# The tail of an attention and feed-forward block: an order of tiles for each engine, and a place for the statistics of each tile

### What is the reference?

```python
def _layernorm(x, axis=-1, eps=1e-05):
    m = jnp.mean(x, axis=axis, keepdims=True)
    v = jnp.var(x, axis=axis, keepdims=True)
    return (x - m) / jnp.sqrt(v + eps)

# attention (x is already normalised)
q = jnp.einsum('bsd,hpd->bhsp', x, q_w) + q_b      # k and v in the same way
scores = jnp.einsum('bhqp,bhkp->bhqk', q, k) / jnp.sqrt(jnp.float32(P))
attn = jax.nn.softmax(scores, axis=2)
ctx = jnp.einsum('bhqk,bhkp->bqhp', attn, v)
concat = ctx.reshape(ctx.shape[0], ctx.shape[1], H * P)
out = concat @ l_w.T + l_b

# feed-forward (x is already normalised)
x_prev = jnp.concatenate([jnp.zeros((B, 1, C), x.dtype), x[:, :-1, :]], axis=1)
xr = mu_r * x + (1.0 - mu_r) * x_prev
xk = mu_k * x + (1.0 - mu_k) * x_prev
r = jax.nn.sigmoid(jnp.einsum('btc,dc->btd', xr, W_r))
k = jnp.einsum('btc,dc->btd', xk, W_k)
k_act = jnp.square(jax.nn.relu(k))
out = r * jnp.einsum('btc,dc->btd', k_act, W_v)

# the whole
x = x + _layernorm(attention(_layernorm(x)))
x = x + _layernorm(ffn(_layernorm(x)))
```

### Which lines change?

Every engine's loop of the tail gets a new order of the same work. With k as the common step, TensorE makes the gate and key products of tile k-7, the value product of k-9, the transpose of k-4 and the projection of k. VectorE normalises the feed-forward output of tile k-11, mixes k-5, makes y of k-2 and the residual of k-1, squares k-7, gates k-9 and adds the attention bias of k. GpSimd and ScalarE follow. The mean, the variance with eps and the inverse deviation of each tile and kind of normalisation get columns of their own in `v_bias`, which is free by then, so GpSimd's powers no longer wait for the normalisation of the tile before. The tile x1 of number `T_ATT + 8` moves to a buffer of its own. The matmuls, sizes, transfers and arithmetic per tile stay as they were.

```diff
--- before.py
+++ after.py
@@ -335,7 +335,7 @@
             return t_ring(n, 0)
 
         def t_x1_tile(n):
-            return x1[:, n % 2, :] if n < T_ATT else t_ring(n, 1)
+            return x1[:, n % 2, :] if n < T_ATT or n == T_ATT + 8 else t_ring(n, 1)
 
         def t_ff_tile(n):
             return ff[:, :] if n == T_FF else t_ring(n, 2)
@@ -380,6 +380,10 @@
             if k == 5:
                 return q[:, part, 0, :, :].rearrange("p s (g c) -> p (s g) c", c=P)[:, 0:PAIRS - 1, :]
             return c_in[:, part, 0:PAIRS - 1, :]
+
+        def t_stat(row, n):
+            at = (row * 16 + n - T_FF) * 4
+            return v_bias[:, at:at + 2], v_bias[:, at + 2:at + 3], v_bias[:, at + 3:at + 4]
 
         def t_bank(n):
             return score[0][:, 0:D] if n % 2 == 0 else side[0][:, 0:D]
@@ -744,24 +748,21 @@
                 if s.thin:
                     split_w(s.i + 2)
 
-            def tail_power(row, moments_done, at, done, n):
+            def tail_power(row, n, moments_done, at, done, first):
+                mean, with_eps, inverse_std = t_stat(row, n)
                 pool.wait_ge(moments_done, at)
-                pool.tensor_tensor(var_eps[:, row:row + 1], mean_var[:, row, 1:2], eps[:, :], ALU.add).then_inc(done, 1)
-                pool.wait_ge(done, n * 2 + 1)
-                pool.tensor_tensor(rstd[:, row:row + 1], var_eps[:, row:row + 1], neg_half[:, :],
-                                   ALU.pow).then_inc(done, 1)
+                pool.tensor_tensor(with_eps, mean[:, 1:2], eps[:, :], ALU.add).then_inc(done, 1)
+                pool.wait_ge(done, (n - first) * 2 + 1)
+                pool.tensor_tensor(inverse_std, with_eps, neg_half[:, :], ALU.pow).then_inc(done, 1)
 
             def tail_att_power(n):
-                pool.wait_ge(t_att_norm, n - T_ATT)
-                tail_power(LN_ATT, t_att, t_at(n, T_ATT, 3, 3), t_att_power, n - T_ATT)
+                tail_power(LN_ATT, n, t_att, t_at(n, T_ATT, 3, 3), t_att_power, T_ATT)
 
             def tail_x1_power(n):
-                pool.wait_ge(t_y, n - T_ATT)
-                tail_power(LN_X1, t_x1, t_at(n, T_ATT, 3, 3), t_x1_power, n - T_ATT)
+                tail_power(LN_X1, n, t_x1, t_at(n, T_ATT, 3, 3), t_x1_power, T_ATT)
 
             def tail_ff_power(n):
-                pool.wait_ge(t_ff_norm, n - T_FF)
-                tail_power(LN_FF, t_ff, t_at(n, T_FF, 3, 3), t_ff_power, n - T_FF)
+                tail_power(LN_FF, n, t_ff, t_at(n, T_FF, 3, 3), t_ff_power, T_FF)
 
             def tail_ka_low(n):
                 hi, lo = t_ka_split(n)
@@ -782,19 +783,19 @@
                 pool.tensor_tensor(t_ff_tile(n), t_ff_tile(n), t_x1_tile(n), ALU.add).then_inc(t_out, 1)
 
             def tail():
-                for k in range(T_ATT, SLOTS + 4):
-                    if k < SLOTS:
+                for k in range(T_FF, SLOTS + 11):
+                    if T_MIX <= k - 5 < SLOTS:
+                        tail_mix_low(k - 5)
+                    if T_ATT <= k - 1 < SLOTS:
+                        tail_x1_power(k - 1)
+                    if T_ATT <= k < SLOTS:
                         tail_att_power(k)
-                    if T_MIX <= k - 2 < SLOTS:
-                        tail_ka_low(k - 2)
-                    if k - 1 < SLOTS:
-                        tail_mix_low(k - 1)
-                    if k < SLOTS:
-                        tail_x1_power(k)
-                    if T_FF <= k - 4:
-                        tail_sum(k - 4)
-                    if T_FF <= k - 3 < SLOTS:
-                        tail_ff_power(k - 3)
+                    if T_MIX <= k - 7 < SLOTS:
+                        tail_ka_low(k - 7)
+                    if T_FF <= k - 9 < SLOTS:
+                        tail_ff_power(k - 9)
+                    if T_FF <= k - 10 < SLOTS:
+                        tail_sum(k - 10)
 
             walk(first_tiles, slot, tail)
 
@@ -995,6 +996,7 @@
             def tail_keep_y(n):
                 if n - 2 >= T_MIX:
                     act.wait_ge(t_mix, t_at(n - 2, T_MIX, 2, 2))
+                act.wait_ge(y_step, y_at(n - 1, 2))
                 act.activation(t_y_tile(n)[:, :, 0:1], t_y_tile(n - 1)[:, :, P:P + 1], ACT.Copy,
                                scale=not_first[:, n % 8 + 1:n % 8 + 2] if n % 8 == 0 else 1.0).then_inc(y_step, 1)
                 act.wait_ge(y_transposed, n + 2)
@@ -1002,15 +1004,16 @@
                                ACT.Copy).then_inc(y_step, 1)
 
             def tail():
-                for k in range(T_ATT, SLOTS + 3):
-                    if T_MIX <= k - 2 < SLOTS:
-                        tail_relu(k - 2)
-                        tail_tanh(k - 2)
-                        tail_ka_high(k - 2)
-                    if k - 1 < SLOTS:
+                for k in range(T_MIX, SLOTS + 4):
+                    if T_MIX <= k - 3 < SLOTS:
+                        tail_relu(k - 3)
+                        tail_tanh(k - 3)
+                    if T_ATT <= k < SLOTS:
+                        tail_keep_y(k)
+                    if T_MIX <= k - 1 < SLOTS:
                         tail_mix_high(k - 1)
-                    if k < SLOTS:
-                        tail_keep_y(k)
+                    if T_MIX <= k - 3 < SLOTS:
+                        tail_ka_high(k - 3)
 
             walk(first_tiles, slot, tail)
 
@@ -1026,6 +1029,16 @@
 
             def low(out, full, high_part):
                 return dve.tensor_tensor(out, full, high_part.bitcast(F32), ALU.subtract)
+
+            def tail_moments_of(row, n, src, sem_, at_src, at_stats):
+                dve.wait_ge(sem_, at_src)
+                dve.bn_stats(stats[:, row, :], src).then_inc(sem_, 1)
+                dve.wait_ge(sem_, at_stats)
+                dve.bn_aggr(t_stat(row, n)[0], stats[:, row, :]).then_inc(sem_, 1)
+
+            def tail_normalise(out, src, row, n):
+                mean, _, inverse_std = t_stat(row, n)
+                return dve.tensor_scalar(out, src, mean[:, 0:1], inverse_std, ALU.subtract, ALU.mult)
 
             def moments(row, src, sem_, at_src, at_stats):
 
@@ -1291,25 +1304,25 @@
                 if n - 8 >= T_ATT:
                     dve.wait_ge(y_transposed, n - 8 + 2)
                 dve.tensor_tensor(t_att_tile(n), t_bank(n), l_bias[:, :], ALU.add).then_inc(t_att, 1)
-                moments(LN_ATT, t_att_tile(n), t_att, t_at(n, T_ATT, 3, 1), t_at(n, T_ATT, 3, 2))
+                tail_moments_of(LN_ATT, n, t_att_tile(n), t_att, t_at(n, T_ATT, 3, 1), t_at(n, T_ATT, 3, 2))
 
             def tail_ff_norm(n):
                 dve.wait_ge(t_ff_power, t_at(n, T_FF, 2, 2))
-                normalise(t_ff_tile(n), t_ff_tile(n), LN_FF).then_inc(t_ff_norm, 1)
+                tail_normalise(t_ff_tile(n), t_ff_tile(n), LN_FF, n).then_inc(t_ff_norm, 1)
 
             def tail_residual(n):
                 dve.wait_ge(t_att_power, t_at(n, T_ATT, 2, 2))
-                normalise(t_att_tile(n), t_att_tile(n), LN_ATT).then_inc(t_att_norm, 1)
+                tail_normalise(t_att_tile(n), t_att_tile(n), LN_ATT, n).then_inc(t_att_norm, 1)
                 dve.wait_ge(t_att_norm, n - T_ATT + 1)
                 dve.wait_ge(tail_x_dma[(0, 1, 1, 1, 1, 2, 2, 3, 3)[n - T_ATT]], 16)
-                if n - 8 >= T_FF:
-                    dve.wait_ge(t_out, n - 8 - T_FF + 1)
+                if n - 8 == T_ATT:
+                    dve.wait_ge(t_out, 1)
                 dve.tensor_tensor(t_x1_tile(n), t_att_tile(n), t_residual(n), ALU.add).then_inc(t_x1, 1)
-                moments(LN_X1, t_x1_tile(n), t_x1, t_at(n, T_ATT, 3, 1), t_at(n, T_ATT, 3, 2))
+                tail_moments_of(LN_X1, n, t_x1_tile(n), t_x1, t_at(n, T_ATT, 3, 1), t_at(n, T_ATT, 3, 2))
 
             def tail_y(n):
                 dve.wait_ge(t_x1_power, 2 * (n - T_ATT) + 2)
-                normalise(t_att_tile(n), t_x1_tile(n), LN_X1).then_inc(t_y, 1)
+                tail_normalise(t_att_tile(n), t_x1_tile(n), LN_X1, n).then_inc(t_y, 1)
 
             def tail_mix(n):
                 dve.wait_ge(y_step, y_at(n, 2))
@@ -1335,24 +1348,24 @@
                     dve.wait_ge(t_gate_step, t_at(n, T_MIX, 2, 2))
                 dve.wait_ge(ffv_done, n + 2)
                 dve.tensor_tensor(t_ff_tile(n), t_v_bank(n), t_ff_tile(n), ALU.mult).then_inc(t_ff, 1)
-                moments(LN_FF, t_ff_tile(n), t_ff, t_at(n, T_FF, 3, 1), t_at(n, T_FF, 3, 2))
+                tail_moments_of(LN_FF, n, t_ff_tile(n), t_ff, t_at(n, T_FF, 3, 1), t_at(n, T_FF, 3, 2))
 
             def tail():
-                for k in range(T_ATT, SLOTS + 3):
-                    if T_MIX <= k - 2 < SLOTS:
-                        tail_squared(k - 2)
-                    if k < SLOTS:
+                for k in range(T_ATT, SLOTS + 11):
+                    if T_FF <= k - 11 < SLOTS:
+                        tail_ff_norm(k - 11)
+                    if T_MIX <= k - 5 < SLOTS:
+                        tail_mix(k - 5)
+                    if T_ATT <= k - 2 < SLOTS:
```

(39 more changed lines are left out.)

### What did one profiled run look like?

One profiled execution on the slowest core, in us unless ns is written; L12 is line 12 of the kernel. 1 busy time (PEld: TensorE's weight loads), 2 busy tenths in 40 slices (PEclk: granted clock), 3 DMA queues, 4 the chain that ended last, 5 costly groups with the idle time before them and its releaser, 6 DMA issues.

```text
span 2788.9 us, 50989 instructions
## 1 busy us (share of the span) xinstructions
PE 2680.2 (96%) x18056; PEld 1677.8 (60%) x18056; DVE 2027.8 (73%) x3378; ACT 1748.3 (63%) x3055; POOL 939.1 (34%) x1481
## 2 busy tenths in 40 slices
PE   7999989999999999999999999999999999999976
PEld 5455455666666666666666666666666666555566
DVE  5666657777777778777777777777877877676665
ACT  3666656666666666666666666666666666666632
POOL 2222223333333333333333333333333333333334
PEclk9999999999999999999999999999999999999987
DMA  8445445654654554554555555465465455435330
GB/s 218 127 115 136 125 122 157 169 146 122 173 140 136 165 154 130 157 165 131 146 164 140 140 163 145 136 169 157 119 165 165 131 149 150 120 105 142 104 128 20
DMA packets 409503, 393.71 MB, mean 141 GB/s; under 512 B 38944, under 2 KB 365984, under 8 KB 409248
## 3 DMA queue, kind: packets, MB, share of 16 engines
q1 hardware_dynamic: 335248, 350.11, 45.8%
q10 hardware_dynamic: 74000, 40.33, 5.0%
HBM read 140.39 MB, written 108.00 MB: 89 GB/s over the span
## 4 chain that ended last, share of the span: by engine, by line
PE 86%; DVE 5%; DMA 4%; issue 3%; POOL 2%; ACT 1%; SPq 0%; ACTq 0%; POOLq 0%; DVEq 0%
PE context L1434 31%; PE score L1424 25%; PE side L1401 17%; PE side L1370 6%; PE context L1370 5%; DVE neg_max L1069 2%; DMA v_pair<-v_scr 1%; DMA w<-w 1%; DVE c_out L1028 1%; DMA v_scr<-v_out 1%; PE side L1376 1%; POOL w L627 0%; PE context L1449 0%; DMA qk_bias<-in_bqk 0%; PE score L1370 0%
## 5 line engine op out<-in xcount | busy, mean ns | idle before, releaser
L839 ACT ACTIVATE e_ring<-score,neg_max 128x1024 f32<-128x1024 f32 x1024 | 1141.8, 1115 | 761.3 <-DVE neg_max L1069 752.0
L1069 DVE TENSOR_REDUCE neg_max<-score 128x1 f32<-128x1024 f32 x1024 | 1222.1, 1217 | 502.0 <-PE score L1424 501.7
L1434 PE MATMUL context<-e_ring,v_scaled 128*64 128x512 f32 x4096 | 944.7, 603 | 16.6 <-POOL v_scaled L659 16.5
L1424 PE MATMUL score<-q,k_own 64*128 64x512 f32 x3072 | 831.4, 402 | 30.6 <-ACT e_ring L839 30.6
L1424 PE MATMUL score<-q,k_moved 64*128 64x512 f32 x3072 | 828.8, 402 | 2.6 <-ACT e_ring L839 2.0
L1424 PEld LDWEIGHTS score<-q,k_own 64*128 64x128 f32 x3072 | 541.4, 185 | 286.9 <-ACT e_ring L839 226.8
L1434 PEld LDWEIGHTS context<-e_ring,v_scaled 128*64 128x64 f32 x4096 | 273.4, 137 | 554.2 <-issue 490.8
L1424 PEld LDWEIGHTS score<-q,k_moved 64*128 64x128 f32 x3072 | 541.4, 185 | 73.8 <-ACT e_ring L839 12.4
L659 POOL TENSOR_TENSOR v_scaled<-v_pair,e_inv 128x128 f32<-128x128 f32 x512 | 203.1, 401 | 999.0 <-DVE e_inv L1073 955.2
L1401 PE MATMUL side<-xt,w 64*128 64x512 f32 x3024 | 505.9, 389 | 5.4 <-DMA w<-w 3.6
L1401 PEld LDWEIGHTS side<-xt,w 64*128 64x128 f32 x3024 | 391.1, 185 | 67.4 <-DMA w<-w 6.6
(11 more groups left out here) (211 smaller groups left out, 2982.1 us busy)
## 6 DMA issues: line engine op xcount, KB each, us to landing
k_moved<-k_own SPq DMA_DIRECT2D x256, 256.0 KB, 3.6
w<-w SPq DMA_DIRECT2D x126, 320.0 KB, 4.9
v_pair<-v_scr SPq DMA_DIRECT2D x63, 512.0 KB, 5.9
c_scr<-c_out ACTq DMA_DIRECT2D x63, 512.0 KB, 3.5
c_low_scr<-c_out SPq DMA_DIRECT2D x63, 512.0 KB, 3.4
c_in<-c_scr SPq DMA_DIRECT2D x56, 512.0 KB, 3.9
c_in<-c_low_scr SPq DMA_DIRECT2D x56, 512.0 KB, 4.9
v_scr<-v_out SPq DMA_DIRECT2D x104, 256.0 KB, 2.3
```

Source lines behind the costliest of these rows:

```text
L839: act.activation(e_ring[:, (2 * kt + h) % (2 * E_KEYS), :], score[h][:, :], ACT.Exp, bias=neg_max[:, kt % 2, h:h + 1], accum_out=e_sum[:, ...
L1069: dve.reduce_max(neg_max[:, kt % 2, h:h + 1], score[h][:, :], AX.X, negate=True).then_inc(max_done, 1)
L1424: mm = pe.matmul(score[h][:, halves(c)], k[rows, kp, keys], q_tile(qp, par, c)[rows, :], start=term == 0, stop=term == 2)
L1434: mm = pe.matmul(context[head_rows(h), halves(c)], v_scaled[:, kt % E_KEYS, head_rows(h)], e_ring[:, (2 * kt + h) % (2 * E_KEYS), halves(c ...
```

### How long did it take before?

| | before |
|---|---|
| median of 3 runs | 2787.92 us (2786.45 to 2791.65) |
| profiled execution, its own time | 2790.74 us |
| its span | 2788.9 us |
| TensorE matmul busy | 2680.2 us (96%) |
| VectorE busy | 2027.8 us (73%) |
| ScalarE busy | 1748.3 us (63%) |
| GpSimd busy | 939.1 us (34%) |
| mean granted TensorE clock | 0.984 of full speed |

### Did it help?

Run time went down by 1.0%.

| | before | after |
|---|---|---|
| median | 2788.64 us (4 runs, 2786.45 to 2791.65) | 2759.78 us (4 runs, 2758.22 to 2763.66) |
| ratio, 95% interval | | 0.9900 (0.9885 to 0.9915) |
| span of the profiled execution | 2788.9 us | 2761.7 us |
| tail: first bias add of the tail to the end | 106.2 us | 78.5 us |
| VectorE busy in the tail | 65.1 us | 66.5 us |

The kernel is 28.9 us faster by the medians. The tail starts at the same place (2682.69 and 2683.17 us) and is 27.7 us shorter, so all of it comes from there. The forecast was 2771 us with a range of 2762 to 2781: the direction was right, and the size fell short by 11 us. (The median before is that of four runs, one more than on the page before.)

The account below looks back on a forecast made before the run. VectorE was to bound the tail, after an unchanged start up to about 2683 us: 59 us of work plus 9 of gaps gives 2751, 16 for the last tile 2767, 4 for clock and start 2771 us; range 2762 to 2781.

Parts of the forecast that it names:

- the ring: In the tail, a chain of waits through every engine for each tile, 9.9 us per tile, with no engine full.
- VectorE would set the pace: In the tail after the change, VectorE as busiest engine limits: about 6.9 us of work per tile, estimated 7.7 with gaps.
- gaps and long normalisations: In the tail up to the last mix, 9 us added to some 59 us of VectorE work, giving 2751 us.
- 4 us for the clock and for a start held by projections: In the tail, 4 us added for a clock falling when projections end and a start held by projections.
- what follows the last mix: At the end of the tail, the last tile alone goes from split to store, 16 us, giving 2767 us.
- The other side: In the tail, TensorE at half clock needs 98 us and 6 behind it: 2789 us, no change (within 0.2%: 0.06).

### Why the change made the kernel faster, and where the forecast of its size failed

**The main cause.** In the tail of the kernel before, VectorE had 65 us of work in 106 us. It idled for 41 us: 17.8 us in front of a square that waited for ScalarE's relu, 12.6 us in front of normalisations that waited for GpSimd's powers. Work of other tiles that was ready stood behind them in program order. The change leaves the work as it is and places one to three steps between most results and their use. The relu wait is 0.8 us after, the power wait 3.0 us, VectorE's idle time 12.0 us, and the tail 78.5 us. With the new orders on the old shared columns for statistics the kernel took 0.9911 of the time of the one before, with everything changed 0.9900, and with the new places alone 0.9997 (0.9988 to 1.0007).

**Right: the ring.** The forecast read the 9.9 us per tile as a ring of instructions rather than a full engine. Three moves inside a step (the square behind the residual, the x1 power and the feed-forward power ahead of the low part of the mix), with the same distances between tiles, took 10.8 us away by the medians and shortened the step to 8.1 us. The other 16.6 us of the tail came only with the whole change, by the traces mostly (9.3 us) from powers that now have a step of other work to hide behind.

**Right up to about 2722 us: VectorE would set the pace.** With 24 statistics instructions added to VectorE's tail, some 7.7 us, the kernel before did not change (1.0001, 0.9991 to 1.0010), and the tail of the one after grew by 4.5 us. Between the first and the fifth mix, 2695 to 2715 us, all of the addition shows. Ahead of that VectorE still idled a little. Behind it the chain of waits of the kernel after (start us, us, what) leaves VectorE and lies mostly on GpSimd, and once on TensorE for 3.3 us:

```profile
2737.83 0.74 POOL k_own L631
...
2739.61 0.74 POOL e_ring L783
2740.35 0.86 issue
...
2741.24 1.26 POOL mix_lo L631
2742.51 0.74 POOL ka_lo L631
```

VectorE is busy there too, for 22.4 of the 23.6 us from 2721.6 to the last mix, but in part because its instructions run longer beside GpSimd's (0.94 us instead of 0.41 for the first of a mix). Which of the two engines limits these last steps was not tried, and the forecast did not have GpSimd in it as a limit.

**Wrong: gaps and long normalisations, 9 us on top of 59.** This is the term that was mis-sized. The forecast had VectorE's work up to the last mix at 59 us and added 9 us, for gaps and for normalisations that run long beside GpSimd; the last mix should have ended 68 us into the tail. It ended at 62.0 us, with 56.7 us busy and 5.3 idle. So the work was 2.3 us less than forecast, and 5.3 us had to be added to it instead of 9. Part of the 9 was counted twice: the 7.0 us busy in 10 us, from which the 6.9 us per tile came, already held the long normalisations, whose mean was 507 ns before and 507 ns after. The two fullest steps of VectorE in the kernel after, by the start of their mix, show 6.5 us (without a feed-forward normalisation) and 6.8 us (with one) where 7.7 had been estimated. The timeline of VectorE (start us, us, engine, line, operation):

```profile
2708.49 0.41 DVE L1332 TENSOR_TENSOR v_out<-v_scaled 128x256 f32<-128x256 f32 x1
...
2715.00 0.41 DVE L1332 TENSOR_TENSOR mix<-y_t 128x256 f32<-128x256 f32 x1
...
2721.80 0.42 DVE L1332 TENSOR_TENSOR v_out<-v_scaled 128x256 f32<-128x256 f32 x1
```

**Wrong: 4 us for the clock and for a start held by projections.** The clock did fall, to 0.66 between 2720 and 2730 us, but VectorE was busy for 22.4 of the 23.6 us from 2721.6 us to the end of the last mix. With two thirds of the tail's projection matmuls left out, the clock of the tail fell from 0.84 to 0.74 and its length stayed (78.4 against 78.5 us). At the start VectorE waited for projections in one place only, for 2.3 us, and that wait ends where the tail is taken to begin. The 4 us were not there. These two terms, 6 and 4 us, less 0.5 for the end and 0.2 for the start, make up the distance of 9.3 us between the forecast of 2771 us and the profiled span of 2761.7 us. The sum was made on the time axis of the trace; a device time is some 1.9 us longer than its span, which the forecast left out, and the profiled execution (2763.66 us) lies 3.9 us above the median of 2759.78. Together that comes to the 11 us by which the forecast missed the median.

**Right: what follows the last mix.** 16 us were forecast for split, products, statistics, normalisation, sum and store of the last tile; 16.5 us were measured. The chain of waits after its last mix (start us, us, what):

```profile
2745.92 1.29 POOL k_moved L631
2747.25 4.21 PE context L1383 x18
2751.47 1.29 PE side L1383 x6
2752.84 0.43 ACT k_own L980
2753.34 0.73 POOL k_own L631
```

Here TensorE at its lower level is on the path: at a granted clock of 0.50 the 18 matmuls take 4.21 us.

**The other side did not come.** The forecast named a TensorE at half clock throughout, with 98 us for its work, as the way to no gain. The tail's mean clock was 0.84; at 0.74, with two thirds of the projection matmuls left out, the time was the same. A clock of 0.50 through a whole tail was not seen in any run.

### What carries over to other kernels?

- Where no engine is full in a stage, look at which instruction each engine waits in front of and whether what stands behind it in program order needed that wait. An instruction whose input comes from a long way round belongs behind the work that is ready, or a step later.
- Moving three pieces of work within a step gave two fifths of the gain here (11 of 28 us); giving every producer a step or more of other work ahead of its consumer gave the rest. Storage for each tile alone gave nothing, and is worth having only for what it permits.
- When a busy time taken from a profile goes into a sum, it already contains the lengthening by neighbours; only idle time is still to be added.

### What did the runs show of the hardware that was not expected?

Some of VectorE's plain tensor-tensor instructions grew when GpSimd became denser. The square of 128x256 took 426 ns on average before and 590 ns after, and in the late steps the first instruction of the mix took 0.95 us instead of 0.41, while GpSimd made a low part. From the timelines of VectorE and of GpSimd in the kernel after:

```profile
2737.79 0.78 POOL L631 TENSOR_TENSOR k_own<-e_ring,k_own 128x256 fp32r<-128x256 f32 x1
```

```profile
2737.90 0.94 DVE L1332 TENSOR_TENSOR mix<-y_t 128x256 f32<-128x256 f32 x1
```

The mix instruction ends 0.27 us after GpSimd's instruction ends, as if it had waited for most of it. The statistics instructions, with one input, kept 427 ns in both kernels. The Trainium skill, page "SBUF — State Buffer", section "SBUF: two separate sides", says that VectorE instructions in a two-port mode, and those with two SBUF inputs when GpSimd's instruction reads SBUF, need a pair of ports that GpSimd shares, and that whoever comes second waits for the whole instruction of the other. By that rule, the trace agrees on who is held up and who is not; the wait comes out a little shorter, as 0.27 us is less than the 0.41 that the mix instruction takes alone.

The same shows in the kernel with the three moves inside a step, where a normalisation that met GpSimd's low part of the mix took 1.37 us, against 0.41 alone:

```profile
2729.45 1.29 POOL L627 TENSOR_TENSOR k_moved<-v_out,k_moved 128x512 fp32r<-128x512 f32 x1
...
2729.52 1.37 DVE L1040 TENSOR_SCALAR e_ring<-e_ring,mean_var,rstd 128x256 f32<-128x256 f32 x1 [0.71 <-POOL rstd L751]
```

In the late steps of the kernel after, where GpSimd is busy for 8.1 of 10 us (2740 to 2750), such waits hold VectorE up, so some of VectorE's 9.5 busy us there is waiting for GpSimd. How much of the tail that costs was not tried.
